# Twins turned in pairs through the projection ring, lone pairs on four quarters of the array, four slots of cross products

### What does this kernel compute?

```python
e = jnp.stack([tbl_0[ids[:, 0]], ..., tbl_31[ids[:, 31]]], axis=1)      # 2048 x 32 x 64
pw = jnp.einsum('bpi,pij->bpj', e[:, ids_x, :], w)                      # all pairs i < j
z = jnp.einsum('bpj,bpj->bp', pw, e[:, ids_y, :])                       # 2048 x 496
h = jnp.concatenate([z, dense_ctx], axis=1)                             # 2048 x 512
h = jnp.maximum(h @ W_top1 + b_top1, 0.0)
h = jnp.maximum(h @ W_top2 + b_top2, 0.0)
y = h @ W_top3
```

### What was edited?

Turns of tiles 1 to 3 are made by twos: eight transposes fill one slot of the ring `proj`, behind the quads at the end of a visit, and VectorE copies the slot of 128x1024 to `vT` in one instruction (tile 0 turns them singly, into the same ring). ScalarE no longer copies turned twins. The tower's parts move from the end of a visit to its middle. A lone unit's four matmuls of 64x64 stand on all four quarters of the array, with the weights and the copied partner laid out to match. The ring of cross products has four slots for two.

```diff
-GROUP_RING, PROJ_RING, PROD_RING, CROSS_RING = 3, 3, 8, 2
+GROUP_RING, PROJ_RING, PROD_RING, CROSS_RING = 3, 3, 8, 4
 SUM_LAG = 3
-LEAD = 6
+LEAD = 5
+TOWER_VISITS = [1, 2, 3, 4, 5, 7, 9, 11]
...
+    ends = [column(n) for n in range(VISIT - 1, TILES * COLUMNS, VISIT)]
+    mids = [column(n) for n in range(VISIT // 2 - 1, TILES * COLUMNS, VISIT)]
...
+            spot = max(s for s in ends if place(*s) <= place(t, first) - LEAD and s < limit and s not in turns)
...
+            turns[spot] = ("T", t, (k, k + 1))
...
+        spots = [s for s in mids if s[0] == t and s[1] > 1]
+        for n, v in enumerate(TOWER_VISITS):
+            towers[spots[v]] = ("M", t - 1, n - 1) if n else ("F", t - 1, 0)
...
+            while len(quads) > VISIT // 2:
+                add_quad(out, *quads.pop(0))
+            if (t, u) in turns:
+                out.append(turns[t, u])
...
-            def turned(t, k):
-                m = TWINS - 1 - k
-                act.wait_ge(s_turn, t * TWINS + k + 1)
-                if t:
-                    act.wait_ge(s_prod, last_use(t - 1, m) + 1)
-                act.activation(vT[:, m, 0:width(t)], desk_ps[:, 0:width(t)], ACT.Copy).then_inc(s_vt, 1)
...
+            def turned(t, ks):
...
+                dve.wait_ge(s_turn, turn_count(t, ks[0]))
+                slot = proj[RING.index(("T", t, ks)) % PROJ_RING]
+                m = TWINS - 1 - ks[-1]
+                dve.tensor_copy(vT[:, m:m + len(ks), 0:width(t)], slot[:, 0:len(ks), 0:width(t)]).then_inc(s_vt, 1)
...
+            def free_slot(n):
...
+                if n >= PROJ_RING:
+                    kind, t, x = RING[n - PROJ_RING]
+                    if kind == "T":
+                        pe.wait_ge(s_vt, turn_count(t, x[0]))
+                    else:
+                        pe.wait_ge(s_prod, UNIT0[t] + x + 1)
+                return proj[n % PROJ_RING]
...
+            def turn(t, ks):
+                into = free_slot(RING.index(("T", t, ks)))
+                for k in ks:
+                    pe.wait_ge(*landed(t, k))
+                    at = (TWINS - 1 - k) % GROUP * P
+                    for blk in range(TILE_BLOCKS[t]):
+                        last = pe.transpose(into[:, ks[-1] - k, blk * P:(blk + 1) * P],
+                                            rows[:, group_turn(t, k) % GROUP_RING, blk, at:at + P], ident[:, :])
                 last.then_inc(s_turn, 1)
...
-                        b = 4 * a + 2 * n
-                        pe.matmul(into[EMBED:P, n, 0:width(t)], lhsT=w_lone_sb[0:EMBED, a, n, :],
-                                  rhs=vT[0:EMBED, b, 0:width(t)], start=True, stop=True)
-                        last = pe.matmul(into[0:EMBED, n, 0:width(t)], lhsT=w_lone_sb[EMBED:P, a, n, :],
-                                         rhs=vT[EMBED:P, b + 1, 0:width(t)], start=True, stop=True)
+                        part = slice(n * EMBED, (n + 1) * EMBED)
+                        for half in range(2):
+                            last = pe.matmul(into[half * EMBED:(half + 1) * EMBED, n, 0:width(t)],
+                                             lhsT=w_lone_sb[part, a, half, :],
+                                             rhs=vT[part, GROUP * a + 2 * n + half, 0:width(t)],
+                                             start=True, stop=True)
```

More of the change, by code:

```diff
@@ L49 @@
 VISIT = 4
-VISITS = COLUMNS // VISIT
 SLOTS = 16
@@ L146, in chunk_pairs @@
         return [(2 * a + n, 2 * m), (2 * a + n, 2 * m + 1)]
-    b = 4 * a + 2 * n
-    return [(2 * b + 2, 2 * b + 3), (2 * b, 2 * b + 1)]
+    return [(2 * b, 2 * b + 1) for b in (GROUP * a + 2 * n, GROUP * a + 2 * n + 1)]
 def z_row(c, half):
@@ L161, in dense_row, with column @@
     return (CROSS_BANK - 1) * P + 32 * (d // 4) + 28 + d % 4
-GROUP_RING, PROJ_RING, PROD_RING, CROSS_RING = 3, 3, 8, 2
+GROUP_RING, PROJ_RING, PROD_RING, CROSS_RING = 3, 3, 8, 4
 SUM_LAG = 3
-LEAD = 6
+LEAD = 5
+TOWER_VISITS = [1, 2, 3, 4, 5, 7, 9, 11]
 def schedule():
-    after = {}
-    mid = [(t, unit_of_column(t, n)) for t in range(TILES) for n in range(1, COLUMNS, VISIT)]
-    end = [(t, unit_of_column(t, n)) for t in range(TILES) for n in range(3, COLUMNS, VISIT)]
     def place(t, u):
         return UNIT0[t] + u
+    def column(n):
+        return n // COLUMNS, unit_of_column(n // COLUMNS, n % COLUMNS)
+    ends = [column(n) for n in range(VISIT - 1, TILES * COLUMNS, VISIT)]
+    mids = [column(n) for n in range(VISIT // 2 - 1, TILES * COLUMNS, VISIT)]
+    turns = {}
     for t in range(1, TILES):
-        limit = None
-        for k in range(TWINS - 1, -1, -1):
-            m = TWINS - 1 - k
+        limit = ends[-1]
+        for k in range(TWINS - 2, -1, -2):
             first = min(u for u, x in enumerate(UNITS[t]) if turned_for(x) > k)
[L186 to L190, removed]
-            limit = spot
[L192 to L200, removed]
+            spot = max(s for s in ends if place(*s) <= place(t, first) - LEAD and s < limit and s not in turns)
+            for m in (TWINS - 1 - k, TWINS - 2 - k):
+                assert place(*spot) >= last_use(t - 1, m), (t, k, spot, last_use(t - 1, m), UNIT0[t])
+            turns[spot] = ("T", t, (k, k + 1))
+            limit = spot
+    towers = {}
+    for t in range(1, TILES):
+        spots = [s for s in mids if s[0] == t and s[1] > 1]
+        for n, v in enumerate(TOWER_VISITS):
+            towers[spots[v]] = ("M", t - 1, n - 1) if n else ("F", t - 1, 0)
+    out, cross, quads, turned = [], [], [], 0
     for t in range(TILES):
@@ L203, in schedule @@
             if t == 0:
-                for k in range(turned, turned_for(x)):
-                    out.append(("T", 0, k))
+                out += [("T", 0, (k,)) for k in range(turned, turned_for(x))]
                 turned = max(turned, turned_for(x))
-            lone = {h for h in range(GROUPS) if ("T", t, TWINS - 1 - GROUP * h) in out and ("L", t, h) not in out
-                    and place(t, u) >= lone_before(t, h) + SUM_LAG or x[:2] == ("lone", h)}
-            out += [("L", t, h) for h in sorted(lone) if ("L", t, h) not in out]
+            for h in range(GROUPS):
+                done = {k for e in out if e[:2] == ("T", t) for k in e[2]}
+                ready = TWINS - 1 - GROUP * h in done and place(t, u) >= lone_before(t, h) + SUM_LAG
+                if ("L", t, h) not in out and (ready or x[:2] == ("lone", h)):
+                    out.append(("L", t, h))
@@ L210, in schedule @@
             out.append(("U", t, u))
-            while waiting and place(*waiting[0]) + SUM_LAG <= place(t, u):
-                out.append(("S", *waiting.pop(0)))
+            while cross and place(*cross[0]) + SUM_LAG <= place(t, u):
+                out.append(("S", *cross.pop(0)))
             if x[0] == "cross":
-                waiting.append((t, u))
+                cross.append((t, u))
                 continue
[L216 to L219, removed]
@@ L220, in schedule @@
-            n = nth(t, u) - t * COLUMNS
+            n = nth(t, u)
+            if n % 2:
+                quads.append((t, n % COLUMNS // 2))
+            if (t, u) in towers:
+                out.append(towers[t, u])
             if n % VISIT < VISIT - 1:
                 continue
[L223 to L237, removed]
+            while len(quads) > VISIT // 2:
+                add_quad(out, *quads.pop(0))
+            if (t, u) in turns:
+                out.append(turns[t, u])
+    out += [("S", *w) for w in cross]
@@ L240, with add_quad, turn_count @@
+    for q in quads:
+        add_quad(out, *q)
+    return out + [("F", TILES - 1, 0)] + [("M", TILES - 1, n) for n in range(MLP)]
+def add_quad(out, t, q):
+    out.append(("R", t, q))
+    if q % SLOTS == SLOTS - 1 or q == QUADS - 1:
+        out.append(("Z", t, q // SLOTS))
 EVENTS = schedule()
+TURNS = [e for e in EVENTS if e[0] == "T"]
+RING = [e for e in EVENTS if e[0] in "TU"]
+def turn_count(t, k):
+    return [n for n, e in enumerate(TURNS) if e[1] == t and k in e[2]][0] + 1
 def tower_kernel(nc, ids, tables, dense, w_cols, w_lone, w1, b1, w2, b2, w3, out):
@@ L346, in _ @@
                         old_t, old_g = (turn - GROUP_RING) // GROUPS, GROUPS - 1 - (turn - GROUP_RING) % GROUPS
-                        pool.wait_ge(s_turn, (turn - GROUP_RING) * GROUP + k % GROUP + 1)
+                        pool.wait_ge(s_turn, turn_count(old_t, (GROUPS - 1 - old_g) * GROUP + k % GROUP))
                         if k % GROUP == 0 and old_g in CROSS:
@@ L403, in load_parameters @@
                 act.dma_start(b2_sb[:, :], b2).then_inc(s_par, 16)
-            def turned(t, k):
-                m = TWINS - 1 - k
-                act.wait_ge(s_turn, t * TWINS + k + 1)
-                if t:
-                    act.wait_ge(s_prod, last_use(t - 1, m) + 1)
-                act.activation(vT[:, m, 0:width(t)], desk_ps[:, 0:width(t)], ACT.Copy).then_inc(s_vt, 1)
             def copy_lone(t, h):
                 wait(act, s_prod, lone_before(t, h) + 1)
```

(36 more changed lines are left out.)

### What does the profiler show before the change?

One profiled execution on the slowest core, in us unless ns is written; L12 is line 12 of the kernel. 1 busy time (PEld: TensorE's weight loads), 2 busy tenths in 40 slices (PEclk: granted clock), 3 DMA queues, 4 the chain that ended last, 5 costly groups with the idle time before them and its releaser, 6 DMA issues.

```text
span 862.5 us, 14816 instructions
## 1 busy us (share of the span) xinstructions
PE 796.5 (92%) x4048; PEld 286.6 (33%) x4048; DVE 575.2 (67%) x499; ACT 602.2 (70%) x4281; POOL 484.1 (56%) x518
## 2 busy tenths in 40 slices
PE   0367999899999999999999999999999999999988
PEld 0123333333333333333333333333333333333333
DVE  0133778688885556888875556788885556888850
ACT  0011688899968568888778568897787557898762
POOL 6777777777777777637257777637347770000000
PEclk9998999999999999999999999999999999999999
DMA  8311311111111111101001111101001110000000
GB/s 312 126 26 28 100 27 28 27 27 28 29 26 27 27 30 27 24 14 28 12 18 28 27 29 27 26 11 27 15 15 28 28 29 6 1 1 2 1 0 1
DMA packets 18498, 27.86 MB, mean 32 GB/s; under 512 B 8865, under 2 KB 9137, under 8 KB 17777
## 3 DMA queue, kind: packets, MB, share of 16 engines
q0 software_dynamic: 16384, 16.81, 8.5%
q1 hardware_dynamic: 1312, 8.53, 2.6%
q10 hardware_dynamic: 720, 1.58, 0.5%
HBM read 26.87 MB, written 0.01 MB: 31 GB/s over the span
## 4 chain that ended last, share of the span: by engine, by line
PE 82%; POOL 7%; ACT 6%; issue 3%; DVE 1%; DMA 1%; DVEq 0%; ACTq 0%
PE proj L557 34%; PE z_ps L571 18%; PE proj L560 13%; POOL rows L354 7%; PE desk_ps L591 6%; ACT prod_x L431 5%; PE proj L547 3%; PE desk_ps L531 3%; PE desk_ps L598 3%; PE proj L591 1%; DVE prod L500 1%; DVE prod_x L513 0%; PE proj L598 0%; ACT vT L410 0%; DMA rows<-tbl,ids_sb 0%
## 5 line engine op out<-in xcount | busy, mean ns | idle before, releaser
L354 POOL DMA_INDIRECT rows<-tbl,ids_sb x512 | 483.4, 944 | 229.0 <-issue 153.9
L500 DVE TENSOR_TENSOR prod<-proj,vT 128x1024 f32<-128x1024 f32 x352 | 416.0, 1217 | 174.3 <-PE proj L557 173.8
L431 ACT ACTIVATE prod_x<-prod_x 128x64 f32<-128x64 f32 x2048 | 489.6, 242 | 46.4 <-DVE prod_x L513 32.8
L431 ACT ACTIVATION_READ_ACCUMULATOR prod_x<-prod_x 128x1 f32 x2048 | 385.9, 188 | 0.0
L557 PE MATMUL proj<-vT,w_sb 64*128 64x512 f32 x1408 | 364.4, 625 | 12.9 <-issue 5.8
L513 DVE TENSOR_TENSOR prod_x<-proj,rows 128x1024 f32<-128x1024 f32 x128 | 156.1, 1219 | 73.1 <-PE proj L560 68.4
L557 PEld LDWEIGHTS proj<-vT,w_sb 64*128 64x128 f32 x1408 | 129.1, 190 | 203.0 <-issue 117.0
L571 PE MATMUL z_ps<-prod,sel 128*32 128x512 f32 x1472 | 176.7, 598 | 0.0
L560 PE MATMUL proj<-w_sb,vT 64*128 64x512 f32 x512 | 138.3, 616 | 0.0
L410 ACT ACTIVATE vT<-desk_ps 128x512 f32<-128x512 f32 x64 | 37.7, 589 | 119.7 <-PE desk_ps L531 119.7
L531 PE MATMUL desk_ps<-ident,rows 128*128 128x128 f32 x256 | 44.0, 297 | 44.7 <-DMA rows<-tbl,ids_sb 42.2
(11 more groups left out here) (28 smaller groups left out, 95.3 us busy)
## 6 DMA issues: line engine op xcount, KB each, us to landing
rows<-tbl,ids_sb POOLq DMA_INDIRECT x512, 2.4
w_sb<-w_cols SPq DMA_DIRECT2D x1, 2944.0 KB, 23.7
w_sb<-w_cols SPq DMA_DIRECT2D x1, 1920.0 KB, 16.0
w_sb<-w_cols SPq DMA_DIRECT2D x1, 1408.0 KB, 11.2
w_sb<-w_cols SPq DMA_DIRECT2D x1, 1024.0 KB, 7.5
w_sb<-w ACTq DMA_DIRECT2D x1, 1024.0 KB
w_sb<-w ACTq DMA_DIRECT2D x1, 512.0 KB
w_sb<-w_cols SPq DMA_DIRECT2D x1, 384.0 KB, 3.1
```

The costliest lines, as they stand in the source:

```text
L354: pool.indirect_dma_start(rows[:, turn % GROUP_RING, blk, at:at + EMBED], None, tables[field], bass.IndirectOffsetOnAxis(ap=ids_sb[:, FIRS ...
L431: last = act.activation(x, x, ACT.Copy, accum_out=z_x[:, blk, at + p:at + p + 1])
L500: dve.tensor_tensor(prod[:, n % PROD_RING, :, 0:width(t)], proj[U % PROJ_RING][:, :, 0:width(t)], target, ALU.mult).then_inc(s_prod, 1)
```

### What were the times without the change?

| | before |
|---|---|
| median of 3 runs | 864.55 us (864.29 to 865.44) |
| the profiled execution, its time | 864.43 us |
| its span in the profile | 862.5 us |
| TensorE matmul (PE) busy | 796.5 us, 92% |
| VectorE (DVE) busy | 575.2 us, 67% |
| ScalarE (ACT) busy | 602.2 us, 70% |
| GpSimd (POOL) busy | 484.1 us, 56% |
| granted TensorE clock | 0.989 |

### What happened to the run time?

New time over old: 1.0058, so slower.

| | before | after |
|---|---|---|
| median (range) of 6 runs | 864.5 us (864.29 to 866.81) | 870.18 us (867.66 to 871.91) |
| ratio to before, 95% interval | | 1.0058 [1.0041, 1.0076] |
| the profiled execution, its time and span | 864.43, 862.5 us | 870.07, 868.3 us |
| granted TensorE clock | 0.989 | 0.976 |

A forecast was written before the change was run, and what follows sets the result against it. TensorE, busy nearly without a gap, was taken to set the time behind the first 85 us. 864.5 - 12.5 (lone units) - 9.5 (turns) + 3 (tower) + 3.5 (ring waits) = 849 us, 841 to 857 in 8 of 10 cases.

The forecast's parts named there:

- the one on the tower: Tower's 24 parts moved to mid-visit: each adds a change of operation, 0.12 us, together 3 us back.
- VectorE's load per visit: Visit of 5.4 units: 6.6 us on VectorE and TensorE; turn visit without tower part: 7.8 on VectorE against 7.6.
- The lone units: Lone units on four array quarters: all four matmuls at once, about 0.95 us, saving 12.5 us over about 14.
- A pair of turns: Turns behind the quads: 24 pairs at about 1.0 us replace 48 single ones at 0.70, saving some 9.5 us.
- the reserve for VectorE: Waits for ring slots, with VectorE already level with TensorE: 3 to 4 us off the gain, 3.5 in the sum.
- The way to the other side that was named: Quarters not together; 24 copies in the three-slot ring stall TensorE 1.2 us each, 29 us: about 887; slower overall 0.07.

### Why was the prediction wrong?

**The main cause of the measured outcome: the flip of the cross sums got a worse place in the list.** The flip is four transposes on TensorE that turn a finished tile's cross sums; ScalarE copies the result, and the first part of the tower reads the copy. The changed kernel flips in the middle of a visit (a group of four column units) instead of at the end of the one before, and in ScalarE's fixed order the copy then stands behind 3.9 us of the next tile's sums, 2.55 us of copies for its lone unit and 3.9 us of sums again, where it stood behind 3.9 us of sums alone. TensorE waited 4.0 us for it in each of three tiles and ran the tower part behind it at a lower granted clock (0.55 to 0.68), 19.5 us in the trace. With the flip put one visit sooner and nothing else touched, the kernel took 849.08 us instead of 870.18.

**The step that failed** is the one on the tower: that moving its parts into mid-visit costs 24 changes of operation of 0.12 us, 3 us in all. It priced the move on TensorE alone, where the price was right (the unit behind a tower part takes 0.97 us for 0.85). The tower is a chain over two engines (flip, ScalarE's copy, first part), and its place against ScalarE's sums moved too; that cost 21.1 us by the medians, 18.3 between the two profiled executions, and turned a gain of about 2% into a loss of 0.6%.

**A second miss: tile 0.** The prediction counted VectorE's load per visit, and not the latency of one copy in its order. In tile 0 a unit needs the twin turned right before it, and VectorE copies it behind the multiplications in front: 2.31 us from one turn to its unit instead of 1.39, and 17.6 us instead of 12.8 over the eight turns behind the gathers. With these copies on ScalarE, beside the sooner flip, the kernel took 844.7 us against 849.08; the intervals overlap, but tile 0's last quads start 5.5 us sooner in the trace.

**The lone units were right.** The forecast was that all four matmuls of a lone unit run at once and save 12.5 us. With that change alone, the kernel before took 853.75 us against 865.29: 11.5 us. A lone unit went from 1.87 to 1.02 us, so VectorE did not take the gain back.

**A pair of turns cost what was forecast, and the reserve for VectorE was not needed.** A pair takes 1.03 us (forecast: 1.0). The prediction took off 3.5 us for waits for ring slots, since a visit seemed to fill VectorE as much as TensorE; behind tile 0 the trace lists no wait of TensorE for VectorE, which is busy 442 of the 575 us from 255 to 830. Turns, tower places and this reserve together were forecast at -9.5 + 3 + 3.5 = -3 us. With both misplacements taken out the kernel took 844.7 us, 9.1 below the kernel with the lone units' change alone (853.75), so the three together, with the four slots, are worth about -9 us. How much of that is due to each was not measured apart.

**The way to the other side that was named did not happen.** It was that the quarters would not run at once and that VectorE's copies would each stall TensorE by 1.2 us, to 887 us. TensorE's waits for these copies are 3.0 us in all, none of them for a pair, and with the copies in place but the flip sooner the kernel is 16.2 us faster than before. The kernel did end on the slower side, by a way that the prediction did not have. That the kernel with the sooner flip took 849.08 us, where 849 had been forecast, is luck: the loss in tile 0, which was not forecast, stands there against a larger gain of the rest. Without the flip's wait and the tile 0 copies the kernel took 844.7 us, below the forecast.

### What carries over to other kernels?

Where all engines follow one fixed list, moving an item moves it against every engine's other work: before pricing a move, write down, for each engine that takes part in the item's chain, what stands between its link and the one before, in the old order and the new. A copy given to an engine with spare time still waits its turn in that engine's order; it belongs there only where its reader comes later, as in tiles 1 to 3, and not where the next instruction reads it, as in tile 0. A wait of some microseconds on TensorE can cost more than itself (here 12.1 us of waits cost 7.4 us more), so look at the granted clock of the stretch behind it.

### What did the runs show of the hardware?

What an idle TensorE costs beyond the wait itself was not the same each time. In the changed kernel, behind each of three waits of 4.0 us, the tower part took 5.30, 6.49 and 6.55 us from start to start for 3.63, at a granted clock of 0.68, 0.55 and 0.55. Behind shorter waits it went either way. Every kernel here waits 2.74 us for the copy of the last tile's cross sums; the part behind it took 5.21 us before the change and 3.51 after (TensorE's timeline, before and then after):

```profile
836.18 5.37 PE L591 MATMUL desk_ps<-z_sb,w_sb 128*128 128x512 f32 x8 [2.74 <-ACT z_sb L437]
841.39 3.60 PE L591 MATMUL proj<-z_sb,w_sb 128*128 128x512 f32 x8
```

```profile
843.62 3.67 PE L613 MATMUL desk_ps<-z_sb,w_sb 128*128 128x512 f32 x8 [2.74 <-ACT z_sb L440]
847.13 3.60 PE L613 MATMUL proj<-z_sb,w_sb 128*128 128x512 f32 x8
```

In the other four profiled executions it took 5.1 to 5.2 us three times and 3.51 once, and with two slots of cross products the parts behind the three waits of 2.6 us took 5.30, 3.60 and 3.60. The granted clock was 0.67 or 0.68 over the slow ones and 1.00 over the others. So a difference of 1.7 us between two executions can come from this alone. The Trainium skill has the mechanism ("TensorE: Matmul & The Clock Gate", Part 1: the array's clock is halved once it has been idle). The granted clock of 0.55 to 0.68 in the stretches behind these waits is in line with it.
